# Graph network stack: edge-tile groups of 12, 14, 14, 14, 10 for 10, 14, 14, 14, 12, and six first tiles fetched by TensorE for five

## The chip, the cores and the metric

The kernel runs on one core of a Trainium2 chip. A time is the device time of one execution in microseconds, and a comparison goes by the median of several executions. The profile is that of one execution, so its clock of events (the span) is set against that execution's own time.

## What is computed

Four graph networks run one after the other over the same 256 nodes of 512 features and the same 8192 edges, each on the normalised and rectified result of the one before, each added to a running sum: seven layers of a softmax-weighted convolution, four blocks of sparse attention, one mean aggregation, and the network that the change touches:

```
x1 = x_nodes[src].reshape(-1, 16, 32)          # one source row per edge
x2 = x_edges.reshape(-1, 16, 32)               # 8192 edges x 512 features, from HBM
contrib = path_coeffs[None, :, None] * x1[:, i1, :] * x2[:, i2, :]     # 64 paths
edge_out = zeros.at[:, i3, :].add(contrib)     # summed into 16 segments of 32
out = zeros.at[dst].add(edge_out.reshape(-1, 512))                     # scattered to 256 nodes
```

The 64 triples (i1, i2, i3) and the coefficients are inputs, known on the chip only.

## The kernel before

Edges lie 128 to a tile, so there are 64 edge tiles. A tile's edge rows, gathered source rows and sums each take 512 values a partition. The last network takes the tiles in five groups (`SIZES`, line 28), since the buffer `big` holds five parts of 14 tiles (`part`, line 149). `EDGE_AT`, `SOURCE_AT` and `SUM_AT` say which part a group uses for what. `START` holds the first tile of each group, `SIZES[-1] // 2` the point where the last group is cut in two (`SPLIT_TILE`, line 42).

VectorE (lines 1468 to 1542) walks each group through eight blocks of eight paths. Every instruction covers all tiles of the group at once: 32 values a tile, so 320 values a partition for 10 tiles, 384 for 12, 448 for 14. In a block that has a set, the first four paths are plain products into `prods` (`set_rows`, line 1499; four instructions), which TensorE multiplies at once with the one-hot destinations of each tile (`sum_set`, line 1044; one matmul a tile, written as two records) into a bank for that set. Two buffers of `prods` take turns, so from its third set on VectorE waits until TensorE has used the set two before (`set_used`, line 1497). Every other path is a product into `prod` (line 1480) and an addition into the sums (line 1489). Group 0 has a set in all 8 blocks, group 1 in 6, groups 2 to 4 in 5 (`SETS_OF`, line 40). Blocks' register values are loaded by VectorE ahead of use (`load_block`, line 1459).

When all paths of a group are summed, TensorE adds the sums of its tiles to the nodes (`sum_tiles` and `add_tile`, line 1030; two matmuls a tile, four records) and goes on to the sets of the next group. In the last group the last two blocks' 12 paths without a set are done on the first half of the tiles and then on the second half, so that TensorE sums the first half while VectorE works on the second. Last, the eight sets' banks, turned by TensorE (`turn_sums`, line 1054), are added by VectorE to x in 32 linked additions (line 1550), and the tile sums in two (line 1553, which waits for all tiles to be summed).

The source rows of a group are fetched by GpSimd with one indirect DMA a tile (`fetch_sources`, line 566), after h has been written to memory. For the first `BY_PE` tiles of group 0 TensorE fetches them instead: it spreads the tiles' source numbers over the partitions in the last attention block (line 969, one matmul a tile), VectorE compares these with the row numbers (`pick`, line 1402; 128 values a tile), and when h is ready TensorE multiplies pick and h (line 1024; two matmuls a tile, four records) and VectorE copies each result to the source part (line 1447). VectorE then clears banks and waits for group 0's edges and sources (lines 1470 and 1471). SyncE loads the edges, two tiles a transfer (`edge_group`, line 419): those of group 0 near the program's start, those of group 1 when group 0's sources have landed. The sums of a group are cleared by VectorE (tiles 0 and 1), ScalarE (2 to 7) and GpSimd (the rest, line 560).

The matmuls of `sum_tiles` and of `mm` carry the lines 1030 and 754 in the profile, those of `sum_set` 1044.

Of the kernel before, what the change touches and what calls it, by code (L numbers as in the profile page):

```python
# [24 lines left out]
NF = 32  # L25
NC = 16
SEGS, EXT, PATHS = 16, 32, 64
SIZES = [10, 14, 14, 14, 12]
GROUPS = len(SIZES)
TG = max(SIZES)  # L30
START = [sum(SIZES[:g]) for g in range(GROUPS + 1)]
assert START[GROUPS] == ET
# [8 lines left out]
SUMMED_OF = [PATHS - 4 * n for n in SETS_OF]  # L41
SPLIT_ROWS, SPLIT_TILE = 12, SIZES[-1] // 2
SET_AT = [sum(SETS_OF[:g]) for g in range(GROUPS + 1)]
# [9 lines left out]
HOT = 8  # L53
LINKS = 28
FILL, FILL_L1_IN, FILL_L3 = 6, (11, 6, 1), 8
BY_PE = 5
BY_ACT = 3
HALFWAY = 5
INDEG = 5
# [70 lines left out]
def gnn_stack_kernel(nc, A, out):  # L130
    COL, NCOL_A, NCOL_B = column_table()
    ctx = ExitStack()
    with ctx:
        def sb(name, shape, dt=F32):
            return ctx.enter_context(nc.sbuf_tensor(name, shape, dt))
# [132 lines left out]

        pick = spare[:, 2 * N:2 * N + NT * BY_PE * P].rearrange("p (t e) -> p t e", t=NT)
        src_first = sb("src_first", [P, BY_PE])  # L270

# [88 lines left out]
        def nodes(ap):  # L360
            return ap.rearrange("(t p) d -> p t d", p=P)
# [3 lines left out]
        def _(sp):  # L365
# [48 lines left out]
            def edge_group(g):  # L414
                rows_of = A["edge_attr_512"].rearrange("(p t) d -> p t d", t=ET)
                for at in range(0, SIZES[g], PIECE):
                    if g and at:
                        sp.wait_ge(x2_in[g], 16 * (at // PIECE))
                    sp.dma_start(part[EDGE_AT[g]][:, at:at + PIECE, :], rows_of[:, START[g] + at:START[g] + at + PIECE, :]
                                 ).then_inc(x2_in[g], 16)  # L420
# [63 lines left out]
            for t in range(NT):  # L484
                sp.wait_ge(h_ready, t + 1)
                sp.dma_start(nodes(h_rows)[:, t, :], h[:, t, :]).then_inc(h_kept, 16)
            sp.wait_ge(x1_in[0], 16 * (SIZES[0] - BY_PE))
            edge_group(1)
# [11 lines left out]
        def _(pool):  # L500
# [61 lines left out]
            def fetch_sources(g):  # L562

                for j in range(BY_PE if g == 0 else 0, SIZES[g]):
                    tile = START[g] + j
                    pool.indirect_dma_start(out=part[SOURCE_AT[g]][:, j, :], out_offset=None, in_=h_rows,  # L566
                                            in_offset=bass.IndirectOffsetOnAxis(ap=src_i[:, tile:tile + 1], axis=0)
                                            ).then_inc(x1_in[g], 16)
# [8 lines left out]
            fetch_sources(0)  # L577
            pool.wait_ge(picked, BY_PE)
            fetch_sources(1)
# [172 lines left out]
        def _(pe):  # L752
            def mm(o, lhsT, rhs, start, stop):
                return pe.matmul(o, lhsT, rhs, start=start, stop=stop)  # L754
# [162 lines left out]
            def block1(b, last):  # L917
# [44 lines left out]
                if last:  # L962
# [4 lines left out]
                    pe.wait_ge(src_first_set, 1)  # L967
                    for j in range(BY_PE):
                        ins = mm(PS[:, 6 + j // 4, j % 4 * P:(j % 4 + 1) * P], src_first[:, j:j + 1].to_broadcast([P, P]),
# [607 lines left out]
```

## Time and profile before

| | |
|---|---|
| median of three executions | 882.88 us (881.46 to 883.64) |
| the profiled execution's own time | 883.63 us |
| its span | 881.8 us |
| TensorE matmul busy | 790.8 us, 90% of the span |
| VectorE busy | 614.4 us, 70% |
| ScalarE busy | 230.2 us, 26% |
| GpSimd busy | 148.8 us, 17% |
| last network: h ready to end | 549.8 to 881.8 us |

Of the 332 us of the last network, VectorE starts the paths of group 0 at 562.35, of group 1 at 611.42, of group 2 at 673.24, of group 3 at 737.36 and of group 4 at 801.57 us. Shares of busy time are means over stages with different limits: what a change in one stage is worth is read from what ends last in that stage, and an engine's idle time is named with what ended it, in brackets behind the row of the timeline.

### The profile page before, as it was taken

What the parts mean: (1) busy time and instruction counts of PE and PEld (TensorE: products, weight loads), DVE (VectorE), ACT (ScalarE), POOL (GpSimd) and SP (SyncE); (2) the same over time, 40 slices, a digit from 0 to 9 for tenths busy, and PEclk for the clock granted to TensorE, in tenths of its full rate; (3) what the DMA queues carried; (4) which work ended last, traced back from release to release, by engine and by line L of the source; (5) the groups of instructions that cost most, each with busy time, mean ns of one, the idle gap of its engine ahead of it and who ended that gap; (6) DMA issues with size and microseconds to landing.
All of it is one profiled execution on the core that took longest, in us unless ns stands there. A gap on an engine that the chain in (4) does not pass through costs nothing.

```text
span 881.8 us, 10539 instructions
## 1 busy us (share of the span) xinstructions
PE 790.8 (90%) x2916; PEld 508.9 (58%) x2916; DVE 614.4 (70%) x1587; ACT 230.2 (26%) x460; POOL 148.8 (17%) x144
## 2 busy tenths in 40 slices
PE   6888898899798999999999999788979995996998
PEld 2455455456367557557558564465666682682673
DVE  8876576576683633633533554688999999999895
ACT  6632133132122321321321211402503403404300
POOL 6000000000011010010000001711461281360000
PEclk9999999999999999999999999899989997998999
DMA  5913332322331333334233100651632443330000
GB/s 201 300 61 96 108 104 98 107 108 95 112 115 55 108 113 116 105 113 129 92 116 105 60 0 21 219 178 28 192 115 72 133 123 85 102 108 0 1 1 24
DMA packets 39255, 88.64 MB, mean 101 GB/s; under 512 B 3906, under 2 KB 4175, under 8 KB 39215
## 3 DMA queue, kind: packets, MB, share of 16 engines
q1 hardware_dynamic: 34496, 72.71, 24.9%
q0 software_dynamic: 4720, 15.47, 5.8%
q8 instruction: 17, 0.28, 0.1%
q14 instruction: 22, 0.18, 0.1%
HBM read 87.12 MB, written 1.05 MB: 100 GB/s over the span
## 4 chain that ended last, share of the span: by engine, by line
issue 36%; PE 32%; DVE 22%; DVEq 7%; POOL 2%; ACT 0%; DMA 0%; POOLq 0%; ACTq 0%; SPq 0%
PE PS L754 24%; DVE big L1489 6%; PE PS L1030 5%; DVE tail L1480 5%; DVEq L1459 3%; DVE prods L1499 2%; DVE tail L1499 2%; POOL rstd L546 2%; DVEq L1463 1%; DVEq L1489 1%; PE PS L763 1%; DVE h L1115 1%; DVEq L1499 1%; PE PS L859 1%; PE PS L785 1%
## 5 line engine op out<-in xcount | busy, mean ns | idle before, releaser
L754 PE MATMUL PS<-big 128*128 128x512 f32 (+1 forms) x368 | 137.4, 525 | 1.9 <-DVE big L1384 1.8
L1480 DVE SCALAR_TENSOR_TENSOR tail<-big,coef 128x448 f32 (+3 forms) x216 | 133.3, 619 | 0.9 <-issue 0.9
L1489 DVE TENSOR_TENSOR big<-big,tail 128x448 f32 (+3 forms) x216 | 121.7, 563 | 12.4 <-DVE tail L1480 11.1
L754 PEld LDWEIGHTS PS<-big 128*128 128x128 f32 x368 | 67.4, 190 | 66.1 <-issue 57.5
L566 POOL DMA_INDIRECT big<-h_rows,src_i x59 | 89.5, 1518 | 81.2 <-PE PS L1030 60.9
L546 POOL TENSOR_TENSOR rstd<-var,minus_half 128x1 f32<-128x1 f32 x36 | 29.1, 811 | 433.5 <-DVE var L1089 431.5
L754 PE MATMUL PS<-hT,big 128*128 128x256 f32 x384 | 84.9, 381 | 4.2 <-ACT hT L676 4.2
L754 PEld LDWEIGHTS PS<-hT,big 128*128 128x128 f32 x384 | 72.3, 190 | 15.5 <-issue 3.9
L1030 PE MATMUL PS<-big,hotd_more 128*128 128x512 f32 x176 | 76.5, 592 | 0.0
L1115 DVE TENSOR_TENSOR h<-PS,h 128x512 f32<-128x512 f32 x26 | 17.9, 688 | 74.0 <-PE PS L754 74.0
L1044 PE MATMUL PS<-hotd_more,tail 128*128 128x256 f32 x256 | 60.6, 391 | 0.5 <-issue 0.5
L733 ACT ACTIVATE big<-consts 128x3072 f32<-128x3072 f32 x5 | 13.8, 2762 | 174.7 <-DVE big L1489 164.4
L1030 PEld LDWEIGHTS PS<-big,hotd_more 128*128 128x128 f32 x176 | 33.4, 190 | 41.6 <-issue 41.6
L1030 PE MATMUL PS<-big,xn 128*128 128x512 f32 x80 | 39.6, 652 | 19.3 <-DVE big L1489 19.3
L1044 PEld LDWEIGHTS PS<-hotd_more,tail 128*128 128x128 f32 x256 | 50.6, 198 | 8.6 <-issue 1.1
L1044 PE MATMUL PS<-hotd_more,prods 128*128 128x256 f32 x240 | 54.1, 379 | 0.0
L754 PE MATMUL PS<-cnt,big 128*128 128x256 f32 x224 | 51.4, 382 | 0.8 <-ACT big L637 0.8
L1044 PEld LDWEIGHTS PS<-hotd_more,prods 128*128 128x128 f32 x240 | 45.6, 190 | 6.2
L754 PEld LDWEIGHTS PS<-cnt,big 128*128 128x128 f32 x224 | 41.4, 190 | 10.5 <-ACT big L637 5.5
L1044 PE MATMUL PS<-xn,tail 128*128 128x256 f32 x120 | 32.4, 418 | 13.4 <-DVE tail L1499 7.8
L1347 DVE TENSOR_SCALAR big<-PS,cols 128x256 f32<-128x256 f32 x16 | 7.0, 480 | 52.1 <-PE PS L754 52.1
L754 PE MATMUL PS<-big,hT 128*128 128x512 f32 x96 | 42.3, 593 | 0.9 <-ACT hT L719 0.9
(203 smaller groups left out, 1091.1 us busy)
## 6 DMA issues: line engine op xcount, KB each, us to landing
big<-in_edge_attr_dram SPq DMA_DIRECT2D x32, 512.0 KB, 3.6
big<-in_L_gnn_vn_W_dram SPq DMA_DIRECT2D x12, 1024.0 KB, 5.4
big<-in_L_gnn_m_w_dram SPq DMA_DIRECT2D x8, 1024.0 KB, 5.4
big<-in_L_gnn_gcn_W_dram SPq DMA_DIRECT2D x7, 1024.0 KB, 5.1
big<-in_L_gnn_wv_dram SPq DMA_DIRECT2D x4, 1024.0 KB, 5.4
big<-in_L_gnn_wq_dram SPq DMA_DIRECT2D x4, 1024.0 KB, 5.2
big<-in_L_gnn_wk_dram SPq DMA_DIRECT2D x4, 1024.0 KB, 5.5
big<-in_L_gnn_wo_dram SPq DMA_DIRECT2D x4, 1024.0 KB, 5.4
```

The lines of the kernel that those rows point to most:

```text
L546: pool.tensor_tensor(into[:, t:t + 1], of[:, t:t + 1], minus_half[:, t:t + 1], ALU.pow).then_inc(ln_est, 1)
L566: pool.indirect_dma_start(out=part[SOURCE_AT[g]][:, j, :], out_offset=None, in_=h_rows, in_offset=bass.IndirectOffsetOnAxis(ap=src_i[:, ti ...
L733: act.activation(cut, zero.to_broadcast([P, (ZERO_CUT[1] - ZERO_CUT[0]) * D]), ACT.Copy).then_inc(acc_zero, 1)
L754: return pe.matmul(o, lhsT, rhs, start=start, stop=stop)
L763: ins = pe.matmul(PS[:, 2 + s, 0:N], hot_s[:, k, s * P:(s + 1) * P], hot_d[:, k, :], start=False, stop=True, skip_group_check=True)
L1030: ins = pe.matmul(PS[:, t, :], hotd(j)[:, t * P:(t + 1) * P], part[SUM_AT[g]][:, j, :], start=False, stop=True, skip_group_check=True)
L1044: ins = pe.matmul(set_bank(SETS - SETS_OF[g] + i), prods[n % 2][:, j, :], hotd(j), start=False, stop=True, skip_group_check=True)
L1115: link(dve.tensor_tensor(to[:, t, :], PS[:, bank + t, :], to[:, t, :], ALU.add))
L1459: dve.load(into, path[0:1, 3 * BLOCK_ROWS * k:3 * BLOCK_ROWS * (k + 1)])
L1480: dve.scalar_tensor_tensor(out=prod[:, slot, tiles, :], in0=xs[:, tiles, bass.ds(i1, EXT)], scalar=coef[:, row:row + 1], in1=xe[:, tiles, ...
L1489: dve.tensor_tensor(o, o, prod[:, slot, tiles, :], ALU.add)._wait_ge(path_step, max(product_at[slot], added_at[0])).then_inc(path_step, 1)
L1499: ins = dve.tensor_tensor(prods[at % 2][:, 0:n, q * EXT:(q + 1) * EXT], xs[:, :, bass.ds(i1, EXT)], xe[:, :, bass.ds(i2, EXT)], ALU.mult)
```

## The change

The first group gets two tiles more and the last two fewer; the groups between keep 14. TensorE picks the sources of six tiles of group 0 instead of five, so that GpSimd fetches six of 12 there instead of five of 10. Everything else is derived: `START`, the number of edge transfers of a group (six for group 0, five for group 4), the instructions' widths, and the cut of the last group (5 and 5 tiles for 6 and 6). The number of paths, sets and instructions of VectorE per group stays.

```
-SIZES = [10, 14, 14, 14, 12]
+SIZES = [12, 14, 14, 14, 10]
...
-BY_PE = 5
+BY_PE = 6
```

## Rows read from the trace of the kernel before

**Rows 1.** Chain of waits, 800 us to the end: start, duration, engine and line.
```profile
801.36 26.45 PE PS L1030 x56
827.81 5.19 PE PS L1044 x24
...
856.76 10.57 PE PS L1030 x24
...
867.55 10.32 PE PS L1030 x24
```
**Rows 2.** Timeline of VectorE, set starts in groups 0 and 4: start, duration, instruction.
```profile
592.31 1.69 DVE L1499 TENSOR_TENSOR prods<-big 128x320 f32 x4
...
598.10 1.69 DVE L1499 TENSOR_TENSOR tail<-big 128x320 f32 x4
...
839.55 1.96 DVE L1499 TENSOR_TENSOR prods<-big 128x384 f32 x4
...
845.94 1.96 DVE L1499 TENSOR_TENSOR tail<-big 128x384 f32 x4
```
**Rows 3.** Groups by line and shape, VectorE, 559 to 866 us: busy, mean ns.
```profile
L1480 DVE SCALAR_TENSOR_TENSOR tail<-big,coef 128x384 f32 x32 | 19.5, 613 | 0.0
...
L1480 DVE SCALAR_TENSOR_TENSOR tail<-big,coef 128x320 f32 x32 | 17.3, 544 | 0.9 <-issue 0.9
...
L1480 DVE SCALAR_TENSOR_TENSOR tail<-big,coef 128x192 f32 x24 | 9.8, 413 | 0.0
```
**Rows 4.** Timeline of all engines, the start of group 0.
```profile
556.95 0.69 DVE L1447 COPY big<-PS 128x512 f32<-128x512 f32 x1 [1.02 <-PE PS L754]
...
557.98 0.95 POOL L566 DMA_INDIRECT big<-h_rows,src_i  x1 [0.30 <-issue]
...
558.67 0.69 DVE L1447 COPY big<-PS 128x512 f32<-128x512 f32 x1 [1.02 <-PE PS L754]
...
561.56 9.05 SPq L419 DMA_DIRECT2D big<-in_edge_attr_dram  x3
```
**Rows 5.** Timeline of all engines, the last attention block.
```profile
518.28 1.28 PE L754 MATMUL PS<-ident,src_first 128*128 128x128 f32 x10
...
519.39 7.03 PE L754 MATMUL PS<-big 128*128 128x512 f32 x16
...
523.03 0.69 DVE L1115 TENSOR_TENSOR x<-PS,x 128x512 f32<-128x512 f32 x1 [1.76 <-PE PS L754]
```
**Rows 6.** Page, part 2: busy tenths of the DMA engines in 40 slices of 22 us.
```profile
DMA  5913332322331333334233100651632443330000
```
**Rows 7.** Timeline of GpSimd before the fetches: idle time in brackets.
```profile
547.47 1.68 POOL L546 TENSOR_TENSOR rstd<-var,minus_half 128x1 f32<-128x1 f32 x2 [4.30 <-DVE var L1089]
```
**Rows 8.** Timeline of VectorE, group 4's third set and the end.
```profile
833.17 1.96 DVE L1499 TENSOR_TENSOR tail<-big 128x384 f32 x4 [2.25 <-PE PS L1044]
...
863.26 0.75 DVE L1489 TENSOR_TENSOR big<-big,tail 128x192 f32 x2
865.92 7.12 DVE L1550 TENSOR_TENSOR x<-x,PS 128x64 f32 x20 [1.92 <-issue]
873.55 4.21 DVE L1550 TENSOR_TENSOR x<-x,PS 128x64 f32 x12 [0.51 <-DVE x L1550]
```
**Rows 9.** Timeline of TensorE: two pauses and the matmuls behind them.
```profile
646.01 3.78 PE L1044 MATMUL PS<-xn,tail 128*128 128x256 f32 x8 [5.41 <-DVE tail L1499]
649.58 5.74 PE L1044 MATMUL PS<-hotd_more,tail 128*128 128x256 f32 x20
655.16 1.89 PE L1044 MATMUL PS<-xn,prods 128*128 128x256 f32 x8
656.89 4.48 PE L1044 MATMUL PS<-hotd_more,prods 128*128 128x256 f32 x20
...
856.76 7.13 PE L1030 MATMUL PS<-big,xn 128*128 128x512 f32 x16 [1.51 <-DVE big L1489]
```
**Rows 10.** Stretches: busy time of each engine, granted clock (PEclk), DMA share, GB/s.
```profile
646.00:650.00 4.00, 3.99 (x9) 3.19 (x10) 3.76 (x7) 0.00 (x0) 3.29 (x3) 0.50 0.53 168
```

## Prediction

> **What bounds the kernel now.** I read the chain of waits of the last network first, then the timelines of VectorE and TensorE where the chain changes engine. From 562 to 801 us the chain runs through VectorE's products and additions: groups 0 to 3 take what VectorE takes, and the block period shows it, 5.79 us from one set's start to the next at 10 tiles and 6.39 at 12 [rows 2]. At 801.36 the chain goes over to TensorE, which sums group 3's 14 tiles for 26.45 us and then needs 5.19 us for group 4's first set [rows 1]. VectorE has reached its third set by then and stands 2.25 us for a buffer [rows 8]. VectorE is the bound again until the first half of the last group is summed; TensorE then needs 10.57 and 10.32 us for the two halves [rows 1]. Beside that, VectorE finishes the second half at 864.01 (863.26 + 0.75) and makes its 32 closing additions until 877.76 (873.55 + 4.21) [rows 8]. TensorE's last matmul ends at 877.87: the two paths end 0.1 us apart. So a gain on TensorE's tail alone shows only so far as VectorE's closing additions come earlier too.
>
> **The change part by part.** *Attention block.* One more tile's numbers are spread: ten records take 519.39 - 518.28 = 1.11 us, so two more take 0.22. The dense matmuls stand right behind them, and VectorE waits for those [rows 5]: **+0.22**. VectorE's two comparisons grow by 128 values each, about 0.14 us each at 69 ns per 64 values [rows 3]; VectorE's 1.76 us of idle hide them [rows 5]. Without that cover they would cost 0.28.
>
> *Edges and clearing.* Group 0's sixth edge transfer is issued at the start, where the second slice of 22 us is full and the third is at a tenth [rows 6]. It is last before a wait in SyncE's queue, so it delays no weight; it costs nothing, and at most its own 2 us or so if the quiet slice were gone. GpSimd clears four tiles for two, ahead of the two power instructions, before which it idles 4.30 us [rows 7]; two tiles more take under 1 us, hidden (uncovered, they would delay h by as much).
>
> *Start of group 0.* TensorE picks a sixth tile; copies follow each other at 558.67 - 556.95 = 1.72 us [rows 4], so VectorE comes to its bank clearing **+1.72** later. GpSimd's sixth fetch comes one spacing later, 0.95 + 0.30 = 1.25 us. The sources of five land before 561.56, when SyncE, which waits for them, issues the next edges; with 1.25 more they land by 562.8, ahead of VectorE at about 563.4. So the TensorE path sets it, and the sum does not pay for both. If the fetch were slower, the larger of the two would stand. Behind the sixth fetch stand GpSimd's 14 for group 1, which nothing awaits until that group starts some 50 us later; ScalarE's two more one-hot tiles are awaited by TensorE alone, which has a set's slack.
>
> *Group 0.* All 8 blocks grow from 320 to 384 values. The six inner periods grow by 6.39 - 5.79 = 0.60 each [rows 2], 3.6. The first block (10 wider instructions) grows by 0.67, and the last with its drain (14) by 0.94 less some 0.2 of idle that the period shows to shrink: **+5.0** in all. TensorE's set of 12 tiles takes 5.19 us [rows 1], under the period of 6.39, so it stays hidden. The lower bound is 4.8 (8 times 0.60).
>
> *Groups 1 to 3* keep widths and counts. In group 1 TensorE has two tiles more to sum, 3.5 us by the 10.57 for six [rows 1]. Before, TensorE stood 5.41 us for the third set there [rows 9], so this fills a pause: 0. It would cost only what exceeds 5.4. The fetch for group 2 waits for that sum and comes 3.5 us later, which nothing awaits until the group's start.
>
> *Group 4 and the end.* TensorE's sum of group 3 is untouched. A set of 10 tiles takes 5.19 x 10/12 = 4.32: VectorE gets its buffer 0.86 earlier, at 832.31 for 833.17, and waits longer there, so what it saved before is lost in that wait. Two periods at 10 tiles save 2 x 0.60. From 845.94 on, four products and two additions save 64 values each and 24 half-width instructions 32 values each. From 192 to 384 values a product grows by 200 ns [rows 3], 33 ns for 32: 6 x 0.067 + 24 x 0.033 = 1.2. The first half is then ready 0.86 + 1.20 + 1.20 = 3.26 earlier, at 853.50. TensorE needs 5/6 of its two halves and ends at 853.50 + 8.81 + 0.22 + 8.60 = 871.13, which is 6.74 earlier. But VectorE saves only 24 x 0.033 = 0.80 more in the second half and ends it at 864.01 - 4.06 = 859.95; the register load and the 32 additions keep their 13.75 us [rows 8], to 873.70. VectorE now ends last, 2.6 us behind TensorE. The last two additions, which waited for TensorE's 877.87, can go at 873.70: **4.17** earlier.
>
> Sum: 0.22 + 1.72 + 5.0 - 4.17 = **+2.77 us**. The profiled execution, span 881.8 and 883.63 with what lies around it, would become a span of 884.6 and 886.4. It lies 0.75 above the median of 882.88, to which the same sum gives 885.65, or +0.31%. Some 0.3% (2.65 us) is what a measurement of this kernel can tell from no change, so the forecast is a small slowdown at the edge of what can be seen.
>
> Why two tiles moved cost more in front than they bring behind: in group 0 VectorE's growth lies on the path in full; in group 4 the part before the third set lies under TensorE's sum.
>
> **The rivals.** *The end follows TensorE after all* (not slower). If the closing additions end before TensorE's 871.13, the gain at the end is 6.74 instead of 4.17 and the sum is +0.2: 883.1. This holds if the load and the 32 additions take under 11.2 us instead of 13.75. For it: the instructions are busy for a part of that only, and 1.92 + 0.51 us of it are idle with no releaser but issue and VectorE itself [rows 8]. Against it: each addition waits for the one before, their number and width do not change, and the idle comes with a register load that remains. Chance 0.15.
>
> *TensorE's clock falls in the longer pause.* Its five sets and their 14 turning records (0.22 for two, from 867.55 - 867.33) end at about 827.81 + 21.6 + 1.5 = 850.9 [rows 1], and the first half is ready at 853.5: a pause of 2.6 us where it was 1.51. After 1.51 the first matmuls kept their pace; after 5.41 a set of 28 records took 3.78 + 5.74 us, where the next one took 1.89 + 4.48 [rows 9], at a granted clock of 0.50, the 1.2 GHz level [rows 10]. The price is up to 3.15 us on TensorE, which would end at 874.28. VectorE at 873.70 covers most of it: 0 to 0.6 more, 886.3 at the upper end. Between 1.51 and 5.41 I know no row that decides. Chance 0.12. The Trainium skill (TensorE: Matmul & The Clock Gate, "HAM oscillation — how this bites in real kernels") says that pauses between bursts of matmuls bring the clock down, so that each burst starts cold. The row behind 5.41 us agrees; the one behind 1.51 us shows that not every pause does it.
>
> *The narrow half-width instructions do not shrink* from 192 to 160 values, since issuing binds. They hold 2 x 24 x 0.033 = 1.6 us of the gain: 887.2. No row shows a product or linked addition with 160 values; the closest, 192, still lies on the line through 320 and 384 [rows 3], which is why I take the line. Chance 0.10.
>
> *Wider instructions cost their full values*, and the idle in a block does not shrink. Then a block of 12 instructions grows by 12 x 0.067 = 0.80 instead of the 0.60 of the periods: group 0 costs 6.4, group 4 gains 0.4 more, together +1.0 against the forecast: 886.7. Against it stand the periods themselves, measured at both widths in this kernel [rows 2]. Chance 0.07. The Trainium skill (VectorE: DVE Perf Modes, "The TRN2 errata — SBUF-src ops pay a fixed extra latency per instruction") gives an fp32 tensor_tensor a fixed cost plus a cycle of 0.96 GHz per value, which is 67 ns for 64 values. The single instructions agree (613 - 544 = 69 ns), the block periods do not grow by that much.
>
> **How the numbers follow.** Forecast 0.56, the rivals 0.15, 0.12, 0.10 and 0.07. The forecast's own spread is about 0.8 us either way (the edges of group 0, the executions' spread): 0.30 of it lies beyond +2.65 and 0.26 within. The three slower rivals give 0.26 to slower and 0.03 to no change; the first rival gives 0.11 to no change and 0.04 to faster. That makes slower by over 0.3% 0.56, within 0.3% 0.40, faster 0.04. The predicted time is the forecast's, 885.7. The range of 883.7 to 887.4 leaves out most of the first rival below, and little above.
>
> **What would show it.** In the profile after: copies at 1.72 us spacing with a sixth; group 0's first product 1.9 us later and its sets 6.39 apart; the starts of groups 1 to 3 all later by 6.9 (0.22 + 1.72 + 5.0); a wait of some 4.2 us at group 4's third set; VectorE's closing additions ending 2 us or more after TensorE's last matmul, and the last two additions waiting for no TensorE. It is wrong if group 0's sets lie less than 0.5 or more than 0.7 further apart, if TensorE's matmul again ends last, or if groups 1 to 3 change their lengths.

## The result and the profile after

The changed kernel takes 885.20 us (883.73 to 887.08, ten executions), the kernel before 882.83 us beside it (881.17 to 884.31, ten). The ratio is 1.003, with a 95% interval of 1.0017 to 1.0043: 1.5 to 3.8 us slower. The forecast was 885.7. The profiled execution took 885.0 us, with a span of 883.2; the one of before took 883.63, with 881.8.

The span grew by 1.4 us. The two traces are compared by the lengths of stages, since the part that no edit touches also differs from one execution to the next (here it was 0.83 shorter after):

| stage | before | after | difference | forecast |
|---|---|---|---|---|
| up to the first matmul behind the last attention block's turning | 510.86 | 510.03 | -0.83 | 0 |
| spread of the source numbers | 1.11 | 1.34 | +0.23 | +0.22 |
| first pick to group 0's first product | 12.54 | 14.03 | +1.49 | +1.72 |
| group 0 | 49.07 | 52.03 | +2.96 | +5.0 |
| groups 1 and 2 | 125.94 | 125.95 | 0 | 0 |
| group 3 | 64.21 | 65.08 | +0.87 | 0 |
| group 4 up to the last two additions | 76.39 | 73.08 | -3.31 | -4.17 |

The 7.4 us of matmuls ahead of the spread and the 30.4 us between the spread and the first pick are equal in both. Timeline of all engines at the start of group 0, after (start, duration, instruction, in brackets the idle time before it and what ended it; the first two rows are the last two copies), and VectorE's sets in group 0:

```profile
558.06 0.69 DVE L1447 COPY big<-PS 128x512 f32<-128x512 f32 x1 [1.02 <-PE PS L754]
559.78 0.69 DVE L1447 COPY big<-PS 128x512 f32<-128x512 f32 x1 [1.02 <-PE PS L754]
...
562.21 0.33 SPq L419 DMA_DIRECT2D big<-in_edge_attr_dram  x1
562.26 0.48 DVE L1450 MEMSET PS<- 128x512 f32 x1
...
563.23 1.97 DVE L1499 TENSOR_TENSOR tail<-big 128x384 f32 x4 [0.49 <-issue]
```
```profile
594.65 1.96 DVE L1499 TENSOR_TENSOR prods<-big 128x384 f32 x4
...
601.03 1.96 DVE L1499 TENSOR_TENSOR tail<-big 128x384 f32 x4
```

The sixth copy stands 1.72 behind the fifth, and the sets lie 6.38 apart, for 5.79 in [rows 2]. The sources had landed at 562.21, when SyncE went on, and VectorE's clearing ended only at 562.74: TensorE's path set the start, with 0.49 us of pause instead of the 0.72 of before.

The timeline of TensorE after, in the last two sums (in the same columns), and then the stretches (busy time of each engine, granted clock, DMA share, GB/s):

```profile
806.09 9.87 PE L1030 MATMUL PS<-big,xn 128*128 128x512 f32 x16 [7.72 <-DVE big L1489]
815.79 17.33 PE L1030 MATMUL PS<-big,hotd_more 128*128 128x512 f32 x40
...
859.25 8.83 PE L1030 MATMUL PS<-big,xn 128*128 128x512 f32 x16 [3.01 <-DVE big L1489]
...
869.86 8.75 PE L1030 MATMUL PS<-big,hotd_more 128*128 128x512 f32 x20
```
```profile
859.00:861.00 2.00, 1.75 (x3) 0.72 (x4) 2.00 (x8) 0.00 (x0) 0.00 (x0) 0.60 0.00 0
861.00:863.00 2.00, 2.00 (x4) 0.93 (x3) 2.00 (x9) 0.00 (x0) 0.00 (x0) 0.54 0.00 0
863.00:865.00 2.00, 2.00 (x6) 0.84 (x5) 2.00 (x8) 0.00 (x0) 0.00 (x0) 1.00 0.00 0
```

And VectorE after, at the third sets of groups 3 and 4 and at the end:

```profile
774.38 2.23 DVE L1499 TENSOR_TENSOR prods<-big 128x448 f32 x4 [0.79 <-PE PS L1044]
...
837.62 1.70 DVE L1499 TENSOR_TENSOR tail<-big 128x320 f32 x4 [4.98 <-PE PS L1044]
...
851.81 0.49 DVE L1489 TENSOR_TENSOR big<-big,tail 128x320 f32 x1 [0.94 <-issue]
...
867.65 7.12 DVE L1550 TENSOR_TENSOR x<-x,PS 128x64 f32 x20 [1.95 <-issue]
875.12 4.21 DVE L1550 TENSOR_TENSOR x<-x,PS 128x64 f32 x12 [0.36 <-DVE x L1550]
879.37 1.29 DVE L1553 TENSOR_TENSOR x<-PS,x 128x512 f32<-128x512 f32 x2
```

The wait at group 4's third set is 4.98 us where it was 2.25 [rows 8]: what VectorE saves with the narrower group ahead of that set is lost there, as forecast. The last pause of TensorE is 3.01 us where it was 1.51 [rows 9], and the 16 records behind it take 8.83 instead of 7.13, at a granted clock of 0.54 to 0.60. That is near the 1.2 GHz level; from 863 on it is at the 2.4 GHz level again. TensorE still ends at 869.86 + 8.75 = 878.61, and VectorE's 32 additions at 879.33. The last two additions follow with no wait behind them: VectorE ends last, by 0.7 us.

### The profile page after: what moved, and what is told of

Same layout as the page of the kernel before. It is cut to its first block, busy times and chain, and to the rows that moved or that the text cites. A ratio compares the mean times of both kernels' runs of the same rounds, so it can differ in the third digit from the quotient of the medians.

```text
span 883.2 us, 10575 instructions
## 1 busy us (share of the span) xinstructions
PE 795.7 (90%) x2934; PEld 512.0 (58%) x2934; DVE 613.2 (69%) x1588; ACT 230.2 (26%) x460; POOL 134.5 (15%) x143
## 4 chain that ended last, share of the span: by engine, by line
issue 35%; PE 34%; DVE 21%; DVEq 7%; POOL 2%; ACT 0%; DMA 0%; POOLq 0%; ACTq 0%; SPq 0%
PE PS L754 23%; PE PS L1030 6%; DVE big L1489 6%; DVE tail L1480 4%; DVEq L1459 3%; DVE prods L1499 2%; DVE tail L1499 2%; POOL rstd L546 2%; DVEq L1463 1%; PE PS L1044 1%; DVEq L1489 1%; PE PS L763 1%; DVE h L1115 1%; DVE x L1550 1%; DVEq L1499 1%
## 5 line engine op out<-in xcount | busy, mean ns | idle before, releaser
L566 POOL DMA_INDIRECT big<-h_rows,src_i x58 | 76.4, 1317 | 85.3 <-PE PS L1030 65.2
L1030 PE MATMUL PS<-big,xn 128*128 128x512 f32 x80 | 42.9, 698 | 19.9 <-DVE big L1489 19.8
L1030 PEld LDWEIGHTS PS<-big,xn 128*128 128x128 f32 x80 | 17.6, 225 | 42.8 <-DVE big L1489 21.4
```

The lines of the kernel that those rows point to most:

```text
L1030: ins = pe.matmul(PS[:, t, :], hotd(j)[:, t * P:(t + 1) * P], part[SUM_AT[g]][:, j, :], start=False, stop=True, skip_group_check=True)
```

## The experiments

Times of experiments are given with the ratio to the kernel before, which ran beside them on the same chip (882.0 to 882.4 us). The mark for a part's length is the first product of group 0; from there to the last two additions (line 1553) the kernel before took 315.61 us in its profile, the changed one 316.14.

### The two edits by themselves

*The sixth pick alone (kernel before):*
```diff
-BY_PE = 5
+BY_PE = 6
```


> Groups as before (10, 14, 14, 14, 12), TensorE fetches six tiles of group 0, GpSimd four. Theory (TensorE's picks and VectorE's copies set the start of group 0): one more record pair pair spread in the attention block, +0.2 us, and one more copy, +1.7 less about 0.2 because the fetched sources no longer hold VectorE; +1.7 us in all, 884.5. Rival (GpSimd's fetches set the start): one fetch less, 1.25 us earlier, about -1.0 us. The two odd stalls of group 0 (blocks of 6.07 and 7.09 us) are open: if they belong to these instructions they stay, and groups 1 to 4 keep their lengths.

Measured: 884.27 us, 1.0025 (1.0009 to 1.0041), +2.3 us. Its trace has the six copies, and nearly all of what they cost is on the path: from the last attention block's first power instruction (line 546, at 503.16) to the first product (563.10) it takes 59.94 us, where the kernel before takes 562.35 - 504.12 = 58.23. That is +1.71, of which 0.23 is the spread, and the theory holds: the sixth copy's 1.72 lacks only the 0.24 by which the pause ahead of the first product gets shorter (0.72 us before, 0.48 here). Beyond that four fetches by GpSimd instead of five bring nothing, since TensorE's path is then the later one.

*The sizes alone (kernel before, five picks):*
```diff
-SIZES = [10, 14, 14, 14, 12]
+SIZES = [12, 14, 14, 14, 10]
```


> Groups 12, 14, 14, 14, 10, TensorE fetches five tiles, GpSimd seven of the first group. Theory: the last of seven fetches lands 2.5 us later than the last of five (two spacings of 1.25), so group 0's first product comes 2.4 us later than before where six picks brought it 1.5 later; the rest as in the changed kernel (group 0 +3.0, group 3 +0.9, end -3.3): +3.0 us, 885.8, some 0.5 to 0.9 above the changed kernel. Rival (TensorE's picks alone set the start): the start stays as before and the sum is +0.5 us.

Measured: 885.88 us, 1.0039 (1.0022 to 1.0056), +3.9. SyncE's next edges and the first product in its trace:

```profile
563.49 4.37 SPq L419 DMA_DIRECT2D big<-in_edge_attr_dram  x2
...
564.28 2.00 DVE L1499 TENSOR_TENSOR tail<-big 128x384 f32 x4 [3.38 <-DMA big<-h_rows,src_i]
```

With seven fetches by GpSimd the sources land only near 563.5, and VectorE waits 3.38 us for them. So at 12 tiles the sixth pick is right: it turns a start 2.67 us later (564.28 - 503.38 = 60.90 from the power instruction) into one 1.72 later. This rests on the traces; the two ratios (1.0039, and 1.0030 for the changed kernel) have intervals that overlap.

### Group 0's stalls

Group 0 grew by 2.96 instead of 5.0, and most of the gap lies in the profiled execution of before, which was not at its usual pace. Two blocks in it are longer (VectorE's timeline, before; the first row is group 0's first product):

```profile
562.35 1.70 DVE L1499 TENSOR_TENSOR tail<-big 128x320 f32 x4 [0.72 <-issue]
...
567.57 1.70 DVE L1499 TENSOR_TENSOR prods<-big 128x320 f32 x4
...
571.66 0.55 DVE L1489 TENSOR_TENSOR big<-big,tail 128x320 f32 x1 [0.63 <-issue]
...
573.64 1.70 DVE L1499 TENSOR_TENSOR tail<-big 128x320 f32 x4
...
579.93 0.55 DVE L1480 SCALAR_TENSOR_TENSOR tail<-big,coef 128x320 f32 x1 [0.88 <-issue]
580.73 1.70 DVE L1499 TENSOR_TENSOR prods<-big 128x320 f32 x4 [0.25 <-issue]
```

The sets at 573.64 and 580.73 come 6.07 and 7.09 after the ones before them, not 5.79, and TensorE stalls at 579.2 and 579.9 as well (0.18 and 0.35 us). The suspicion was that the transfers for group 1, which run then, disturb both engines. So they were delayed (kernel before):
```diff
             sp.wait_ge(x1_in[0], 16 * (SIZES[0] - BY_PE))
+            sp.wait_ge(path_step, 24)
             edge_group(1)
...
             pool.wait_ge(picked, BY_PE)
+            pool.wait_ge(path_step, 24)
             fetch_sources(1)
```


> Kernel before, but SyncE's edges and GpSimd's sources of group 1 are only fetched once VectorE has made 24 of the 64 steps of group 0, some 19 us later; the DMA engines are quiet in the first blocks. Theory (transfers slow the supply of instructions in group 0): the second and third block lose the excess over 5.79 us (0.28 and 1.30), the time falls by up to 1.6 us, or the excess turns up in later blocks where the transfers now run. Rival (the stalls belong to the place in the program): the blocks of 6.07 and 7.09 stay, 0 us.

Measured: 888.97 us, 1.009 (1.007 to 1.011). The stalls are gone, but VectorE now waits 5.53 us for group 1's edges, and that is where most of the 7 us went. And four other kernels with ten tiles in group 0 and early transfers have no stalls either: from the first set to the last it is 39.99 to 40.07 us in them, 40.11 here, 41.53 in the profile of before. So the delay shows nothing about the stalls: they belong to that one execution, and their cause stays open. With 12 tiles the same seven periods take 44.15 to 44.21 us in all eight profiles. Against unstalled ten tiles that is +4.1 for seven periods, and about +4.5 for the whole group (52.03 for 47.6): the forecast's 5.0 is near the usual growth, and the 2.96 is not. The stalls hold some 1.6 of the missing 2.04. The rest is in the last block, which grew by 0.31 (7.85 for 7.54) and not by the forecast's 0.74.

### The end: which engine is last

*Four matmuls of no use in TensorE's last pause (changed kernel):*
```diff
             turn_sums(6, 7)
+            pe.wait_ge(sums_out, 8)
+            keep_warm(7, 4)
             sum_tiles(GROUPS - 1, 0, SPLIT_TILE, STEP_AT[GROUPS - 1] + 2 * SUMMED_OF[-1])
```
Here and below `keep_warm` multiplies two constants into a part of a bank that is not used any more. The wait keeps the four matmuls behind the copy of the last set's sums.

> Changed kernel, with 4 such matmuls only in the last pause, ahead of the first half of the last group. Theory of the prediction (VectorE's closing additions end last): TensorE's first half runs at full pace, its last matmul comes 1.7 us earlier, the time stays: 0 us, 885.2. Rival (TensorE's tail sets the end): -1.7 us.

Measured: 884.30 us, 1.0022 (1.0007 to 1.0037); the changed kernel has 1.0030. TensorE and VectorE in its trace:

```profile
858.92 7.13 PE L1030 MATMUL PS<-big,xn 128*128 128x512 f32 x16 [0.89 <-DVE big L1496]
...
867.82 8.75 PE L1030 MATMUL PS<-big,hotd_more 128*128 128x512 f32 x20
```
```profile
837.28 1.70 DVE L1506 TENSOR_TENSOR tail<-big 128x320 f32 x4 [4.32 <-PE PS L1044]
...
867.30 7.12 DVE L1557 TENSOR_TENSOR x<-x,PS 128x64 f32 x20 [1.94 <-issue]
874.78 4.21 DVE L1557 TENSOR_TENSOR x<-x,PS 128x64 f32 x12 [0.36 <-DVE x L1557]
879.02 1.29 DVE L1560 TENSOR_TENSOR x<-PS,x 128x512 f32<-128x512 f32 x2
```

The first half is summed at full pace again (7.13), and TensorE ends at 876.57. VectorE's additions end at 878.99, 2.4 us behind it. The time alone leaves both expectations open (0.6 to 3.3 us over the kernel before, and the rival's would be about 0.7). The trace decides: from group 4's third set to the last two additions it takes 879.02 - 837.28 = 41.74 us here and 41.75 in the changed kernel, though TensorE's last sum comes earlier by 1.7. So the slow clock in the last pause was covered.

*Half of the closing additions (changed kernel; 16 of the 32 additions to the result are left out):*
```diff
-                for q in range(4):
+                for q in range(2):
```


> Changed kernel with 16 of VectorE's 32 closing additions left out (half of each set's sums are not added, the output lacks them). Theory with the prediction's numbers (TensorE ends 2.6 us ahead of VectorE): -2.6 us; with TensorE's slow first half after the pause of 3.0 us, which leaves it 0.7 us ahead: -0.7 us. Rival (TensorE's tail sets the end): 0.

Measured: 884.52 us, 1.0022 (1.0004 to 1.0041). The additions now end at 873.63, and the last two wait for TensorE:

```profile
869.95 8.75 PE L1030 MATMUL PS<-big,hotd_more 128*128 128x512 f32 x20
```
```profile
867.96 5.67 DVE L1550 TENSOR_TENSOR x<-x,PS 128x64 f32 x16 [1.95 <-issue]
878.81 1.29 DVE L1553 TENSOR_TENSOR x<-PS,x 128x512 f32<-128x512 f32 x2 [5.18 <-PE PS L1030]
```

The ratio is that of the run with four matmuls, and its interval overlaps the changed kernel's, so the time tells nothing by itself. In the trace VectorE's additions end 6.0 us earlier behind the third set (837.92 here), but the last two additions come only 0.9 earlier (40.89 for 41.75): TensorE's slow last sum stands right behind VectorE. In an execution with a slow clock there, both ends must come down for a gain at the end.

### The pace of the sum ahead of group 4

In both kernels VectorE waits at group 4's third set, and what it waits for is TensorE's sum of group 3, whose first 16 records start slowly after a pause of almost 8 us (9.28 in [rows 1]'s 26.45, 9.87 after, for 7.13 at full pace). The row of before:

```profile
801.36 9.28 PE L1030 MATMUL PS<-big,xn 128*128 128x512 f32 x16 [7.87 <-DVE big L1489]
```

So matmuls of no use were put ahead of that sum.

*Fourteen (kernel before; these, placed by `mm`, each start a new sum in the unused half of the bank that holds one set's sums; the result then lacks sums, presumably those that the set had so far):*
```diff
+                    keep_warm([0, 0, 0, 0, 14][g])
                     sum_tiles(g - 1, 0, SIZES[g - 1], STEP_AT[g])
```


> Kernel before, with 14 matmuls without use (128x256, 0.43 us each) in TensorE's queue ahead of the sum of group 3, in the pause of 7.9 us. Theory (the pause brings the clock down and group 4's start pays for it): the sum of 14 tiles takes 24.2 us instead of 26.45, VectorE's wait of 2.25 us at group 4's third set goes to about 0, and everything behind it comes 2.2 us earlier: -2.2 us, 880.7. Rival (the slow first tiles are not the clock's, or VectorE is the bound at the end anyway): 0 us.

Measured: 882.02 us, 1.0004 (0.9989 to 1.0019). Nothing was gained, and the trace says why: the fill ended 2.04 us before the sum could start, and the slow start stayed, at a granted clock of 0.51 (last row, TensorE's busy time and the clock in that stretch).

```profile
793.27 6.21 PE L754 MATMUL PS<-iota_f,ident 128*128 128x256 f32 x28
801.52 8.83 PE L1030 MATMUL PS<-big,xn 128*128 128x512 f32 x16 [2.04 <-DVE big L1494]
```
```profile
802.00:804.00 2.00, 2.00 (x4) 0.51 0.03 8
```

*Fifteen (kernel before):*
```diff
+                    keep_warm(4, [0, 0, 0, 0, 15][g])
                     sum_tiles(g - 1, 0, SIZES[g - 1], STEP_AT[g])
```


> Kernel before, with 15 such matmuls ahead of the sum of group 3 (14 left a pause of 2.04 us and a slow start, and gained nothing). Theory (a pause of 2 us is enough to bring the clock down, one of 1.5 is not): the sum takes 24.2 us instead of 26.45, VectorE's wait at the third set goes from 2.25 to about 0, -2.2 us, 880.4. Rival (the shorter wait comes back at the end, or the start stays slow after 1.5 us): 0.

Measured: 880.14 us, 0.9985 (0.9971 to 0.9999): 2.1 us faster between the medians, 0.1 to 2.6 by the interval. The pause was 1.28, the sum ran at full pace from its first record, and the third set came with no wait:

```profile
789.87 6.64 PE L1059 MATMUL PS<-iota_f,ident 128*128 128x256 f32 x30
797.78 7.13 PE L1030 MATMUL PS<-big,xn 128*128 128x512 f32 x16 [1.28 <-DVE big L1494]
```
```profile
827.44 1.97 DVE L1504 TENSOR_TENSOR tail<-big 128x384 f32 x4
```

By its median this is the fastest kernel of the study, ahead of both the one before and the changed one, by little.

*The same fifteen in the changed kernel:*

> The changed kernel with 15 matmuls of no use ahead of the sum of group 3 alone. Theory (the pace of that sum after the pause sets group 4's third set): the wait there falls from 4.98 to about 2.2 us, group 4 and the end come 2.8 earlier: 882.4 for 885.2. Rival (VectorE's closing part or something outside the stage takes it, as the other executions of the kernel with three fills seem to say): 885.0, no gain.

Measured: 882.40 us, 1.0009 (0.9996 to 1.0021), or +0.05 us against the kernel before beside it, where the changed kernel had +2.37: 2.3 us less between the medians, 1.9 by the ratios. The wait at the third set fell to 2.25:

```profile
810.24 7.13 PE L1030 MATMUL PS<-big,xn 128*128 128x512 f32 x16 [1.22 <-DVE big L1494]
...
860.67 7.13 PE L1030 MATMUL PS<-big,xn 128*128 128x512 f32 x16 [3.01 <-DVE big L1494]
```
```profile
839.03 1.70 DVE L1504 TENSOR_TENSOR tail<-big 128x320 f32 x4 [2.25 <-PE PS L1044]
```

The theory holds. So in the changed kernel it is that sum which sets when group 4 goes on, and its pace is worth what the wait says.

*Fills ahead of the sums of groups 2 and 3 and in the last pause (changed kernel), and the same kernel again:*
```diff
+                    keep_warm(4, [0, 0, 0, 18, 15][g])
                     sum_tiles(g - 1, 0, SIZES[g - 1], STEP_AT[g])
...
+            pe.wait_ge(sums_out, 8)
+            keep_warm(7, 4)
```


> Changed kernel, with matmuls without use (128x256, 0.43 us each, accumulating into an unused half of a bank) in TensorE's pauses: 18 ahead of the sum of group 2 (pause 9.1 us), 15 ahead of the sum of group 3 (7.7 us), 4 ahead of the last group's first half (3.0 us). They leave pauses of 1.2 to 1.4 us, and after 1.5 us the matmuls of the kernel before kept their pace. Theory (the pauses bring the clock down and the next sum pays): the sums of 14 tiles take 24.2 us instead of 27.3 and 27.0, VectorE's wait at group 3's third set (0.8) goes, the one at group 4's (5.0) falls to 2.2: -3.6 us against the changed kernel, 881.6. Rival (VectorE alone sets groups 3 and 4): 0.

> The changed kernel with 18, 15 and 4 matmuls of no use ahead of the sums of groups 2 and 3 and of the last half, once more, for a second profile. If the gain of the first profile is the kernel's, the last network again takes about 312.5 us from the first product to the last addition and the time is 881 to 882; if that profile was the exception, 315 to 316 and 884.6, and the trace shows in which stage the 3 us lie.

Measured: 884.57 us, 1.0029 (1.0018 to 1.004), and the second time 885.34, 1.0033 (1.0009 to 1.0057). The first profile, of an execution of 880.92 us, shows the expected 312.52 us from first product to last additions; the second, of 886.85 us, shows 314.18. The part by which they differ is one row, the first from the first profile, the other from the second:

```profile
804.73 7.13 PE L1030 MATMUL PS<-big,xn 128*128 128x512 f32 x16 [2.63 <-DVE big L1496]
```
```profile
808.97 8.83 PE L1030 MATMUL PS<-big,xn 128*128 128x512 f32 x16 [2.63 <-DVE big L1496]
```

Behind the same fill and the same pause of 2.63 us the sum starts at full pace in one execution and slowly in the other, and VectorE waits 2.24 and 3.94 us at the third set. The rest of their difference lies ahead of the last network (502.82 and 507.10 at the power instruction). The theory's 881.6 did not come: by the medians (2.3 and 3.0 us over the kernel before) the three fills gain nothing over the changed kernel, and the first profile is of the fastest of its 13 executions. Even the second profile's 314.18 lies only 0.4 under the 314.61 of the kernel with the four matmuls in the last pause. That most executions start slowly at that sum would fit the medians, but only these two were profiled.

*Both sums' fills in the kernel before:*
```diff
+                    keep_warm(4, [0, 0, 0, 18, 15][g])
```


> The kernel before with matmuls of no use ahead of the sums of group 2 (18) and of group 3 (15). Theory: group 2's sum delays nobody in the kernel before (no wait at group 3's third set), so this is as with the 15 alone: 880.1. Rival (the fill ahead of group 2's sum costs in most executions what the other gains, which would tell why the changed kernel with three fills gains in one execution only): 882.5 to 883.

Measured: 881.32 us, 0.999 (0.9975 to 1.0006), between the two expectations, and the interval (880.1 to 882.9) leaves both open. The trace shows the coupling that both left out:

```profile
734.44 7.13 PE L1030 MATMUL PS<-big,xn 128*128 128x512 f32 x16 [1.31 <-DVE big L1494]
...
789.38 6.64 PE L1059 MATMUL PS<-iota_f,ident 128*128 128x256 f32 x30
798.65 8.83 PE L1030 MATMUL PS<-big,xn 128*128 128x512 f32 x16 [2.63 <-DVE big L1494]
```
```profile
830.00 1.96 DVE L1504 TENSOR_TENSOR tail<-big 128x384 f32 x4 [1.81 <-PE PS L1044]
```

The fill ahead of group 2's sum does its work (7.13, where that sum starts with 9.25 in the kernel with 15 alone). But TensorE is then through with group 3's sets earlier, the 15 matmuls start and end earlier, and the pause that they leave grows from 1.28 to 2.63. That brought the slow start and the wait back in this execution. The pause grows in the same way in the changed kernel with three fills against the one with 15 alone (2.63 and 1.22). The times of the two fills and of the 15 alone (0.999 and 0.9985) can't be told apart.

### Two tiles from group 3 instead

```diff
-SIZES = [12, 14, 14, 14, 10]
+SIZES = [12, 14, 14, 12, 12]
```


> Group sizes 12, 14, 14, 12, 12 with six tiles fetched by TensorE: the front as changed, the last group as before, and the two tiles taken from group 3 instead. By the theory that each group which VectorE bounds costs its block periods: the front costs what it cost in the changed kernel (0.23 + 1.49 + 4.7 = +6.4), group 3 gives back 9 blocks of 0.60 (5.4), and TensorE's sum of it gets 3.5 us shorter, so that VectorE's wait of 2.25 us at the last group's third set goes: -2.25. Sum about -1.3, 881. By the rival that the end can't move (the last group's part is as in the kernel before, and a wait elsewhere takes the gain of the shorter sum): +1.0, 883.3.

Measured: 882.63 us, 1.0007 (0.9995 to 1.002): no difference. The interval (881.9 to 884.1) leaves out the theory's 881 and holds the rival's 883.3. TensorE's sum of group 2 and VectorE at the third sets of groups 3 and 4 and at the end:

```profile
744.28 9.10 PE L1030 MATMUL PS<-big,xn 128*128 128x512 f32 x16 [9.09 <-DVE big L1489]
```
```profile
775.92 1.96 DVE L1499 TENSOR_TENSOR prods<-big 128x384 f32 x4 [2.03 <-PE PS L1044]
...
834.34 1.96 DVE L1499 TENSOR_TENSOR tail<-big 128x384 f32 x4
...
879.10 1.29 DVE L1553 TENSOR_TENSOR x<-PS,x 128x512 f32<-128x512 f32 x2 [0.35 <-PE PS L1030]
```

The wait at group 4's third set is gone, as the theory said. But a new one of 2.03 us stands at group 3's: the narrower group brings VectorE there before TensorE has summed group 2. From first product to last additions it takes 312.53 us, where the kernel before takes 313.65 in an unstalled profile (the one with fourteen fills, which gained nothing): -1.1, and +1.71 at the start, together +0.6 for the +0.3 measured.

## Why the prediction was right

*Spread and start.* +0.22 came as +0.23. The start came as +1.49 for +1.72; spread and start together are +1.72 from the power instruction on (59.95 for 58.23), and +1.71 with the sixth pick alone. The 1.72 is the copies' spacing, and the choice between the two paths (TensorE's, not the fetches') was right. It held by about half a microsecond: with five picks for 12 tiles the fetches are the later ones. What the term lacks is the 0.23 by which the pause ahead of the first product got shorter (0.49 for 0.72): the prediction took the kernel before to be held by TensorE's path alone, but in three runs with the same start (pauses of 0.77, 0.88 and 0.90) that pause is put down to the sources' DMA.

*Group 0.* The step that misses its number most in the two profiles is this one: 5.0 forecast, 2.96 found. The term itself was about right: 0.60 a block was 0.59, the first block grew by the 0.67 forecast, and the group grew by some 4.5 against unstalled executions. Its last block was mis-sized: 0.94 less 0.2 of idle was forecast, and 0.31 found, since the idle in that block shrank by some 0.6 (0.97 to 0.42 in front of one addition alone). What failed beside that was the base: the starts of [rows 2] are of undisturbed blocks, but the profiled execution held about 1.6 us of stall in two other blocks of the same group. The prediction set its sum on a base that had this in it. For the median, which the forecast was also given for, the stalls did no harm.

*Groups 1 to 3.* Groups 1 and 2 kept their lengths. Group 3 grew by 0.87 in this profile, through a wait of 0.79 for TensorE at its third set: the sum of group 2 started more slowly (9.99 us for the first 16 records, 8.97 before, after a pause of 9.1 in both). It is in the profile of the sizes alone as well (0.91), and not in the changed kernel with four matmuls in the last pause, with half the closing additions or with 15 matmuls ahead of group 3's sum (there the sum of group 2 starts with 8.91, 9.01 and 9.13). So it is the pace of that execution and not the change: the prediction did not see that VectorE has almost no slack at that set. By its own words ("if groups 1 to 3 change their lengths") it named this as a sign of being wrong, and in the profile the sign is there.

*Group 4 and the end.* -4.17 forecast, -3.31 found. The wait that takes what VectorE saved is there: the third set comes 31.33 after the group's start for 31.60, 0.27 earlier instead of 0.86, since the sum of group 3 started 0.59 more slowly in that execution (27.04 for 26.45). In the other profiles with nothing in that pause the set comes after 31.69 and 31.83 with 12 tiles and after 30.68, 30.78 and 31.39 with ten, so that the gain ahead of it is about 0.7 on average. The two periods are 5.78 each. Behind the third set 3.04 were gained instead of 3.31: it takes 44.79 us from there to the last two additions before and 41.75 after, and in the other runs that keep all closing additions it is within 0.03 of one of these two, but for one (41.98, with the sizes alone). From the fifth set on there is 0.47 more without work, 0.94 in front of 851.81 for 0.47 in this row of before:

```profile
848.36 0.56 DVE L1489 TENSOR_TENSOR big<-big,tail 128x384 f32 x1 [0.47 <-issue]
```

The closing part gives some 0.2 of it back, beyond what was forecast (0.36 for 0.51 between the additions, and no wait of 0.20 ahead of the last two). The half-width instructions shrink as the line said (a product 377 ns for 413, an addition 317 for 353): that rival falls. With the third set as late as the sum's pace makes it and these two, the term is explained.

*Which engine is last.* VectorE, as forecast, but by 0.7 and not by 2.6 us. The second rival came true on TensorE and not in the time: the pause was 3.01, the granted clock went to 0.54, and the first half took 1.70 longer. The prediction gave this mechanism up to 3.15 and found that VectorE covers it; the run with four matmuls in that pause shows that it does. The forecast's 2.6 lacks this 1.70, since it took TensorE's halves at full pace. So rival one (the end follows TensorE) falls, rival three falls, and rival four falls with the periods of 6.38.

*The sum.* 0.23 + 1.49 + 2.96 + 0.87 - 3.31 = +2.24, less the 0.83 ahead of it, is the +1.4 of the spans. With the usual group 0 (4.5), no wait in group 3 and -3.7 for group 4 (0.7 ahead of the third set, 3.0 behind it) the sum is 0.23 + 1.49 + 4.5 - 3.7 = +2.5, against +2.4 measured between the medians. The forecast of +2.77, a small slowdown at the edge of what can be told, was right in size, and so was its reason: in group 0 all growth lies on the path, and in group 4 a part of the gain lies under TensorE's sum. That sum was shown to be what binds, by the two kernels in which it was made faster. That the number came so close is in part luck: the costs of the start and of group 0 were put 0.7 too high, the gain of group 4 about 0.5 too high, and these errors nearly cancel.

## What to carry to other kernels

When work is moved between stages of a pipeline, ask in each stage which engine is awaited at the next hand-over: a narrower stage gives back only what lies behind the last wait for the other engine, and the run with 12, 14, 14, 12, 12 shows that relief at one wait (2.25 us) comes back as a new one a stage earlier (2.03). Before a sum rests on the periods of one profiled execution, look for stalls among the same stage's other periods. Matmuls of no use in a pause paid here in both kernels where they left 1.2 to 1.3 us of it; where they left 2.0 to 2.6, the slow start stayed in three of four profiles, and speeding up the stage ahead had moved them out of place in three of these four.

## What the runs showed of the hardware

The pause of TensorE and the pace behind it, over all 14 profiles (the sums of groups 2 and 3 and the last group's first half; first 16 records, 7.13 us at full pace):

| pause, us | first 16 records, us |
|---|---|
| 0.89 to 1.52 (14 cases) | 7.13 in each |
| 2.04 | 8.83 |
| 2.37 | 7.13 |
| 2.63 (three) | 7.13, 8.83, 8.83 |
| 3.01, 3.01, 3.02, 3.09 | 8.83, 7.13, 8.62, 8.83 |
| 7.70 to 9.09 (19 cases) | 8.76 to 10.10 |

Pauses up to 1.52 never cost anything, those from 7.70 on always 1.6 to 3.0 us. Between 2.0 and 3.1 both came, at 2.63 in the same kernel with the same rows ahead, so the pause's length alone does not decide there; what does was not found. Ahead of group 1's third set, eight profiles have a pause of 1.90 to 1.93. In six the set behind it ran at full pace (1.99 and 4.48 us for its 8 and 20 records), in two it did not, one of them the changed kernel's own, at a granted clock of 0.65 in the mean from 650 to 654 (it is 1.00 from 646 to 650):

```profile
649.86 2.50 PE L1044 MATMUL PS<-xn,tail 128*128 128x256 f32 x8 [1.92 <-DVE tail L1499]
652.16 5.70 PE L1044 MATMUL PS<-hotd_more,tail 128*128 128x256 f32 x20
```

The prediction knew no row between 1.51 and 5.41; at these places both outcomes stand from 1.9 to 3.1, and no row lies between 3.1 and 5.3. The Trainium skill (TensorE: Matmul & The Clock Gate, "Part 1: The HAM clock gate") says that the chip's watch over TensorE's activity runs freely and is not tied to the start of the program, so that the moment at which the clock rises varies from run to run; the same for its falls would fit these rows, and no run here shows it.

The same code ahead of the last network took 501.71 us in one profile and 508.43 in another (first power instruction of the last attention block). One profile's span says little about a change of 2 us, and the lengths of stages say much more.
